# State times C of a Mamba tower: all sixteen products of a group on VectorE

## The diff under test

Two constants and one call. `on_dve(n)` is now true for every n, so GpSimd makes no product with C, ScalarE copies no C to SBUF, and VectorE makes the product of step 15 after its scan.

```diff
-    DVE_EVERY, DVE_FIRST = 4, 2
+    DVE_EVERY, DVE_FIRST = 1, 0
...
                 scan(g, NS - 1)
+                if on_dve(NS - 1):
+                    times_c(g, NS - 1)
```

## The computation

```python
def step(state, inp):
    x_t, d_t, B_t, C_t = inp
    decay = jnp.exp(d_t[:, :, None] * A)
    state = decay * state + B_t[:, None, :] * x_t[:, :, None]
    y_t = jnp.sum(state * C_t[:, None, :], axis=-1) + x_t * D
    return (state, y_t)
...
y = jnp.swapaxes(ys, 0, 1) * jax.nn.silu(z)
return y @ W_out
```

## Where the time went without the edit

| what | us |
|---|---|
| time, median of 3 (2844.65 to 2846.17) | 2845.13 |
| span of the profiled execution, first to last instruction | 2841.9 |
| VectorE busy | 2639.6 (93%) |
| TensorE busy | 2033.9 (72%), granted clock 0.877 |
| GpSimd busy | 1419.3 (50%) |
| ScalarE busy | 1207.1 (42%) |
| VectorE idle for `b_ps` of TensorE (L680) | 60.2 in 39 waits |
| VectorE idle for the norm statistics of GpSimd (L363, L372) | 60.2 in 29 waits |
| TensorE projections: L659, L637, L669, L720, L646, L754 | 232.2, 121.4, 119.1, 117.1, 58.6, 59.4 |

### Profiler output for the unedited kernel

One profiled execution on the slowest core, in us unless ns is written; L12 is line 12 of the kernel. 1 busy time (PEld: TensorE's weight loads), 2 busy tenths in 40 slices (PEclk: granted clock), 3 DMA queues, 4 the chain that ended last, 5 costly groups with the idle time before them and its releaser, 6 DMA issues.

```text
span 2841.9 us, 16991 instructions
## 1 busy us (share of the span) xinstructions
PE 2033.9 (72%) x4964; PEld 919.9 (32%) x4964; DVE 2639.6 (93%) x1484; ACT 1207.1 (42%) x1736; POOL 1419.3 (50%) x434
## 2 busy tenths in 40 slices
PE   6676767776776776767776776767767777777746
PEld 2232333332333323333333333323333333333313
DVE  5789999999999999999999999999999999999996
ACT  2644453543534444454533534444444533544221
POOL 3345655445655455555445554455554456534432
PEclk9788988988898988989988889888989889898878
DMA  2000000000000000000000000000000000000000
GB/s 87 0 10 0 2 23 2 1 23 2 23 2 0 23 1 23 2 22 2 0 23 2 22 2 0 23 2 22 2 13 12 0 22 2 22 0 0 15 0 22
DMA packets 18067, 32.37 MB, mean 11 GB/s; under 512 B 3469, under 2 KB 12699, under 8 KB 17601
## 3 DMA queue, kind: packets, MB, share of 16 engines
q1 hardware_dynamic: 14912, 29.48, 3.1%
q0 software_dynamic: 3072, 2.10, 0.3%
HBM read 21.08 MB, written 16.78 MB: 13 GB/s over the span
## 4 chain that ended last, share of the span: by engine, by line
DVE 43%; issue 23%; POOL 21%; PE 11%; ACT 1%; DVEq 1%; POOLq 0%; DMA 0%; ACTq 0%
DVE bx L927 20%; POOL ch L386 10%; DVE bx L918 8%; PE y_ps L704 5%; POOL e L352 3%; PE y_ps L698 3%; DVE c L981 2%; POOL rs L372 2%; DVE x L851 2%; DVE cv L885 2%; POOL delta L377 2%; POOL held L346 2%; DVE ch L936 2%; DVE yg L945 1%; DVE x_hat L851 1%
## 5 line engine op out<-in xcount | busy, mean ns | idle before, releaser
L386 POOL TENSOR_TENSOR ch<-bx,cb 128x2048 f32<-128x2048 f32 x192 | 936.9, 4880 | 1224.5 <-DVE bx L927 1170.0
L927 DVE TENSOR_TENSOR_SCAN bx<-dec,bx 128x2048 f32<-128x2048 f32 x256 | 1348.8, 5269 | 0.0
L704 PE MATMUL y_ps<-ch,ident 128*128 128x512 f32 x2048 | 1071.5, 672 | 137.2 <-POOL ch L386 137.2
L518 ACT ACTIVATE dec<-delta,a_neg 128x508 f32<-128x508 f32 x1024 | 651.6, 709 | 520.5 <-DVE bx L927 509.6
L704 PEld LDWEIGHTS y_ps<-ch,ident 128*128 128x128 f32 x2048 | 439.3, 218 | 672.9 <-issue 473.4
L918 DVE TENSOR_TENSOR bx<-xc,b_ps 128x2048 f32<-128x2048 f32 x256 | 581.1, 2270 | 64.6 <-PE b_ps L680 60.2
L508 ACT COPY cb<-c_ps 128x512 f32<-128x512 f32 x192 | 112.0, 583 | 873.0 <-PE c_ps L689 799.9
L689 PE MATMUL c_ps<-bc_parts,pick 96*128 96x512 bf16 x256 | 110.8, 433 | 362.2 <-DVE ch L936 353.1
L659 PE MATMUL pj<-xc,w_eff 128*128 128x512 f32 x512 | 232.2, 597 | 7.0 <-DVE bc_rest L895 6.7
L680 PE MATMUL b_ps<-bc_parts,pick 96*128 96x512 bf16 x256 | 112.2, 438 | 124.6 <-DVE bx L918 120.8
L689 PEld LDWEIGHTS c_ps<-bc_parts,pick 96*128 96x128 bf16 x256 | 25.4, 99 | 451.5 <-DVE ch L936 400.0
(11 more groups left out here) (104 smaller groups left out, 1603.7 us busy)
## 6 DMA issues: line engine op xcount, KB each, us to landing
spill<-e SPq DMA_DIRECT2D x16, 512.0 KB, 4.6
h<-spill SPq DMA_DIRECT2D x16, 512.0 KB, 4.0
out<-h SPq DMA_DIRECT2D x15, 512.0 KB, 2.9
w_in_sb<-in_w_in SPq DMA_DIRECT2D x1, 1024.0 KB, 4.8
e<-in_emb,ids_now POOLq DMA_INDIRECT x64, 2.6
bx<-in_w_xd_t SPq DMA_DIRECT2D x1, 1024.0 KB, 5.1
bx<-in_w_dt SPq DMA_DIRECT2D x1, 1024.0 KB, 7.1
w_out_sb<-in_w_out SPq DMA_DIRECT2D x1, 512.0 KB, 8.3
```

The costliest lines, as they stand in the source:

```text
L386: pool.tensor_tensor(ch[:, n % CH_RING, :, :], bx[:, n % BX_RING, :, :], over_dt(cb[:, cb_slot(n), :]), ALU.mult).then_inc(weighted_pool, 1)
L518: last = act.activation(seq(dec[:, n % DEC_RING, d, :])[:, :, 1:L], seq(delta[:, q, d, :])[:, :, 1:L], ACT.Exp, scale=a_neg[:, d, n:n + 1])
L704: last = pe.matmul(y_ps[:, d, :], ident[:, :], ch[:, n % CH_RING, d, :], start=False, stop=(n == NS - 1))
L927: dve.tensor_tensor_scan(flat, dec[:, n % DEC_RING, :, :].rearrange("p d t -> p (d t)"), flat, 0.0, ALU.mult, ALU.add).then_inc(scanned, 1)
```

## Forecast, written ahead of the run

The prediction took VectorE to bound the kernel: 2845 us + 422 for products - 217 for scans - 150 for shorter operations and waits + 527 for order = about 3427, stated as 3420 us, range 3260 to 3530.

## On the chip

Slower: a run takes 35.2% more time than it did.

The changed kernel took 3845.59 us (median; 3844.56 to 3846.04) against 2844.96 us: a ratio of 1.3516, 95% interval 1.3497 to 1.3535. The forecast was 3420 us with a range of 3260 to 3530, so the direction held and the size did not: the loss was 1000 us where 575 were expected.

The account below looks back on a forecast made before the run.

Parts of the forecast that it names:

- VectorE's own work: On VectorE: 192 more products +422 us, scans -217, shorter operations and waits for GpSimd's statistics -150; about +55 us.
- The order: In TensorE's step: projections stand between the wait for VectorE's product and the next B; 565 us, some 38 already waited.
- The length of that wait: VectorE's idle in a step without other VectorE work: about 1.2 us plus the projection, 3.4 to 3.6 us.
- The rival of the forecast: VectorE never waits for these broadcasts, GpSimd's products cost it over 2.2 us each: about 2835 us; chance of faster 0.02.

## Review

### Why the forecast had the right direction and too small a size

**The main cause** is that TensorE and VectorE took turns. With both flags true, TensorE waits for VectorE's product of step n-1 before it makes the projections of step n, and broadcasts the B that VectorE needs next only behind them. VectorE's wait for B grew from 60.2 to 819.6 us, and its share of the span fell from 93% to 72% though it had 134.5 us more to do. With the one needed broadcast of C put behind the projections instead of ahead of them, and nothing else different, the kernel took 3036.4 us instead of 3789.9.

The 1000 us divide as follows when the parts are undone one after another (another order would share them out differently). What the low clock cost lies inside the second row, for with C behind them the projections took 752.1 us of TensorE time, and 1146.9 with C ahead of them; by itself it was measured, as 309.8 us, with both broadcasts of C in place.

| part | measured as | us |
|---|---|---|
| second broadcast of C | both broadcasts, less the early one alone | 55.7 |
| projections between product and next B | C ahead of the projections, less C behind them | 753.5 |
| round trip for C and B after each product | C behind the projections, less C behind the next B | 96.8 |
| what is left with the order mended | C behind the next B, less the kernel before (2845.3 in the runs beside it) | 94.3 |

**VectorE's own work: right.** The forecast added 422 us for the products and took back 217 us for scans and 150 us for shorter operations and waits for GpSimd, +55 in all. By the profile the products added 439 us of busy time and the scans gave back 204; the quantizer's step (`c<-c`, L981) fell from 75.9 to 12.7 us, the norm's apply (`x<-h`, L851) from 73.3 to 22.7 and a small scaling (`scale<-amax`, L968) from 11.9 to 3.1. The durations of all VectorE instructions sum to 122 us more; the busy time, which counts the overlap of neighbours once, grew by 134.5. Waits for GpSimd's statistics fell from 60 to 3 us. That is +77 us net, or 0.4 us for each of the 192 products: one costs 2.3 us of busy time, and each product that GpSimd no longer made gave back 1.9 us on average, 1.06 of it in the scans (204 / 192). With the order mended the whole change cost 94.3 us, or 3.3%.

**The order: right in kind.** The forecast said that a step without other work on VectorE would idle for C, the projection, C again and B. The timeline shows exactly this sequence.

**The length of that wait: wrong, and this is the step that failed.** The forecast put it, for a step without other VectorE work, at about 1.2 us plus a projection of 3.4 to 3.6 us. Its sum for a group was 19 us for the broadcasts plus 46 for TensorE's projections and transposes (745 us over 16 groups), less 30 of other VectorE work that runs meanwhile: 35 us, 565 in all. The term that was mis-sized is the 46. The projection of 3.4 to 3.6 us was read where TensorE had come straight from other work, with a granted clock of 1.00, and the 46 us come from a kernel in which most projections ran so (597 to 608 ns a matmul of 128 x 512). Behind a wait for VectorE's product they begin at 0.50 (823 to 924 ns a matmul). Steps of this kind idled 6 to 7 us, and projections of eight matmuls took 5.0 to 6.2 us. Over the kernel the projections and transposes took 1153.2 us of TensorE time instead of 758.2, nearly all of it ahead of a B that VectorE needed next: 72 us in a group instead of 47 (the 46 leaves one small group of matmuls out). VectorE waited 819.6 us for B, 88.8 for the convolution's input and 71.8 for the last residual, which also come from projections: 980 us, 415 more than the forecast's 565 and close to its whole error of 426. Its own sum gives 16 x (19 + 72 - 30) = 976 us with the measured projections put in, so the other two terms taken together were about right; how near each is by itself was not measured.

When TensorE was kept busy in its wait with matmuls that nobody reads, in the same bad order, the projections fell to 817.5 us (51 us in a group, which makes 640 us of such waits; 638 were measured) and the kernel to 3535.8 us, 309.8 us less and 116 us from the forecast.

The sign was there before the change. In the trace of the kernel before, TensorE idles 8.50 us for VectorE's product at a mean clock of 0.71, and behind it the broadcasts of C and B took 0.61 and 0.63 us at 0.50, against 0.38 at 1.00, and a sum of eight matmuls 5.80 us against 3.60. A broadcast from its timeline, and its table of stretches (granted clock in the third column from the right):

```profile
1048.41 0.63 PE L680 MATMUL b_ps<-bc_parts,pick 96*128 96x512 bf16 x1
```

```profile
1035.90:1039.40 3.50, 3.50 (x9) 1.33 (x7) 3.50 (x3) 2.55 (x4) 2.58 (x1) 1.00 0.00 0
1039.50:1048.00 8.50, 0.01 (x1) 0.00 (x0) 8.42 (x2) 0.00 (x0) 1.85 (x1) 0.71 0.00 0
1048.00:1049.50 1.50, 1.49 (x3) 0.86 (x4) 0.33 (x1) 0.77 (x2) 0.00 (x0) 0.50 0.00 0
```

The forecast used the idle time behind them, 1.22 us, and did not apply the same clock to the projection that it was about to put in that place.

**The rival of the forecast**, that VectorE would never wait and the kernel come out near 2835 us, failed on both its conditions: VectorE waited in 192 of 256 steps for B, and GpSimd's products had cost it 1.9 us each, not over 2.2. Even with C broadcast behind the next B, where VectorE's waits for B were 32.3 us in all, the kernel took 2939.6 us.

**Why GpSimd's products had cost VectorE what they did.** In the kernel before a GpSimd product ran from 1027.80 to 1032.33; a scan begun at 1029.66 took 6.95 us, which is the 2.67 us to the product's end and about 4.3 of its own:

```profile
1027.80 4.53 POOL L386 TENSOR_TENSOR ch<-bx,cb 128x2048 f32<-128x2048 f32 x1 [9.09 <-DVE bx L927]
```

VectorE's products with a PSUM operand took 2.25 to 2.29 us whether or not GpSimd was at work. This agrees with the Trainium skill, page "SBUF — State Buffer", section "SBUF: two separate sides": an exclusive lock held for the whole instruction between a GpSimd operation that reads SBUF and a VectorE operation with two SBUF inputs, where the later one fully blocks.

### What to carry to other kernels

- When work moves from one engine to another, read what the other engines' lists wait for afterwards. Here TensorE's wait (for C's bank to be free again) moved in twelve of sixteen steps from ScalarE's copy of C to VectorE's product, which comes last in a step, and everything listed behind the wait, though it had nothing to do with it, became part of the path to the next B. Put a wait directly ahead of what needs it, behind the independent work.
- Take a matmul's duration for a new place from a row with the same history, not from the fastest row of that shape: behind an idle stretch, eight matmuls cost 5.0 to 6.2 us where they cost 3.6 in a busy one, and only matmuls that somebody waits for make this a loss.
- Two conditions that were never true together (here the two `if`s around the broadcast of C) can both become true when a constant changes; count the instructions in the page's groups (512 for 256) to see it.

### What the runs showed of the hardware that was not expected

- What the lower clock cost depended on where the slow matmuls stood. With C behind the projections TensorE still had idle stretches (mean granted clock 0.859) and sums of 5.9 us instead of 3.6, while VectorE waited 4.7 us for sums in the whole kernel; in the changed kernel (0.797) the slow matmuls were the projections ahead of B, and keeping the clock up took 309.8 us off. With C broadcast behind the next B the projections took 870.1 us, 112 more than in the kernel before, and VectorE waited only 32.3 us for B.
- Useless matmuls can pay: 4224 of them, 977 us of TensorE time, raised the mean granted clock from 0.797 to 0.944 and shortened the kernel by 8.1% (3845.59 to 3535.81).
- A scan of 128 x 2048 took 8.62 us instead of 4.42 when it began 0.17 us after a GpSimd operation of 4.50 us: its length is that of the rest of GpSimd's operation and of a scan by itself, within 0.2 us.
- VectorE's operation with two constants on 128 x 1024 values in SBUF (`c<-c`, L981) took 4.91 us when it began 0.40 us into a product of GpSimd's of 4.75 us, and 0.69 us without one.
